# The bias row of an output projection: from an addition on GpSimd to a matmul into the projection's bank

**Profile.** How to read it: one execution, slowest core, us unless ns; L and a number is a source line. 1 busy time by engine, 2 the same in 40 slices (tenths; PEclk the granted TensorE clock), 3 DMA queues, 4 the chain that set the end, 5 groups by cost and what they waited for, 6 DMA issues and landing times.

```text
span 664.6 us, 18905 instructions
## 1 busy us (share of the span) xinstructions
PE 514.2 (77%) x6132; PEld 427.6 (64%) x6133; DVE 504.8 (76%) x1434; ACT 371.4 (56%) x818; POOL 348.9 (53%) x438
## 2 busy tenths in 40 slices
PE   4999999999668999999999500888898898893000
PEld 4877777777557777787787400677787787882000
DVE  2588898889543788899999581787787887874884
ACT  1598999999513788888887400333443444440221
POOL 2278988898620012176555877933433433432564
PEclk8899999999988999999999755889999999997555
DMA  4531322333210000011111162011211111114432
GB/s 153 139 75 49 90 81 83 87 81 87 82 27 13 2 10 19 14 47 42 43 39 40 60 189 75 22 53 48 59 48 52 55 48 55 52 48 123 116 99 61
DMA packets 60663, 42.65 MB, mean 64 GB/s; under 512 B 7472, under 2 KB 56624, under 8 KB 60592
## 3 DMA queue, kind: packets, MB, share of 16 engines
q1 hardware_dynamic: 54204, 31.23, 18.0%
q0 software_dynamic: 4352, 8.95, 4.1%
q10 hardware_dynamic: 2036, 1.52, 0.7%
HBM read 23.29 MB, written 14.20 MB: 56 GB/s over the span
## 4 chain that ended last, share of the span: by engine, by line
PE 41%; DVE 8%; ACT 7%; issue 6%; POOL 4%; DMA 3%; ACTq 0%; DVEq 0%; SPq 0%; POOLq 0%
PE ps_s L954 5%; PE ps_pt L1048 5%; PE ps_pt L1131 4%; ACT prob L409 4%; PE ps_s L1121 3%; PE ps_y L1147 3%; PE ps_o L1147 3%; PE ps_s L1122 2%; PE ps_s L1123 2%; DVE x_all L916 2%; PE ps_y L1146 2%; PE ps_o L1146 2%; POOL packed L536 2%; PE ps_in L1112 2%; ACT tok_t L397 2%
## 5 line engine op out<-in xcount | busy, mean ns | idle before, releaser
L564 POOL DMA_INDIRECT results<-probt,xs_place x72 | 69.0, 958 | 108.0 <-DVE probt L893 103.7
L536 POOL DMA_INDIRECT packed<-x_all,slot_u x64 | 65.4, 1022 | 50.3 <-DMA x_all<-x_all 34.6
L1048 PE MATMUL ps_pt<-shapes,prob 128*128 128x128 f32 x512 | 78.3, 277 | 8.2 <-ACT prob L409 5.9
L464 ACT ACTIVATE x_hi<-ps_in,columns 128x128 fp32r<-128x128 f32 x72 | 32.9, 457 | 80.1 <-PE ps_in L1112 80.1
L1031 PE MATMUL ps_o<-vb,probt 128*64 128x18 f32 x2048 | 71.4, 212 | 7.4 <-DVE res L696 4.1
L470 ACT ACTIVATE h_hi<-ps_pt 128x512 fp32r<-128x512 f32 x72 | 43.0, 597 | 55.9 <-PE ps_pt L1131 55.9
L1031 PEld LDWEIGHTS ps_o<-vb,probt 128*64 128x64 f32 x2048 | 65.0, 138 | 13.9 <-DVE res L696 5.4
L409 ACT ACTIVATE prob<-prob 128x1024 f32<-128x1024 f32 x64 | 67.9, 1062 | 7.9 <-POOL prob L544 7.8
L544 POOL TENSOR_TENSOR prob<-prob,neg_max 128x1024 f32<-128x1024 f32 x32 | 60.8, 1901 | 21.4 <-DVE neg_max L777 21.4
L954 PE MATMUL ps_s<-kx,q_sb 64*64 64x256 f32 x1024 | 70.0, 389 | 0.7 <-DVE prob L780 0.6
L377 ACT ACTIVATE probt<-ps_pt 128x1024 f32<-128x1024 f32 x64 | 65.5, 1024 | 8.2 <-PE ps_pt L1048 6.8
(11 more groups left out here) (163 smaller groups left out, 1378.1 us busy)
## 6 DMA issues: line engine op xcount, KB each, us to landing
xs<-packed SPq DMA_DIRECT2D x72, 64.5 KB, 1.8
w_given<-in_expert_w SPq DMA_DIRECT2D x32, 128.0 KB, 2.3
ctx_in<-in_ctx SPq DMA_DIRECT2D x32, 64.0 KB, 3.0
b_wide<-in_b SPq DMA_DIRECT2D x32, 64.0 KB, 3.2
scratch<-res SPq DMA_DIRECT2D x32, 64.0 KB, 2.4
x_all<-x_all SPq DMA_DIRECT2D x32, 64.0 KB, 1.8
src_all<-scratch SPq DMA_DIRECT2D x8, 256.0 KB, 5.9
prob<-results SPq DMA_DIRECT2D x8, 256.0 KB, 3.7
```

The costliest lines, as they stand in the source:

```text
L536: nc.gpsimd.indirect_dma_start(out=packed, out_offset=bass.IndirectOffsetOnAxis(ap=slot_u[:, c, q:q + 1], axis=0), in_=x_all[:, q, c, :], ...
L564: nc.gpsimd.indirect_dma_start(out=results, out_offset=bass.IndirectOffsetOnAxis(ap=xs_place[:, kp % 4, :], axis=0), in_=y_sb[:, kp % 4, : ...
L1048: m = nc.tensor.transpose(ps_pt[:, h * P:(h + 1) * P], prob[:, p % 2, 2 * h:2 * h + 2, :], ident[:, :])
```

**Old kernel.**

- median of 3 runs: 668.52 us (665.89 to 668.63)
- profiled execution: 666.53 us, span 664.6 us
- PE busy: 514.2 us (77%), 6132 instructions
- PEld busy: 427.6 us (64%)
- DVE busy: 504.8 us (76%), 1434 instructions
- ACT busy: 371.4 us (56%), 818 instructions
- POOL busy: 348.9 us (53%), 438 instructions
- mean granted clock of TensorE: 0.906

**Computes.**

```python
# cross-attention, then x = x + out
ctx = einsum('bhqk,bhkd->bhqd', softmax(scores + decay), V)
out = einsum('bsd,ed->bse', ctx, wo) + bo

# self-attention of the next layer, src = layernorm(x)
ctx = einsum('bhst,tbhd->sbhd', softmax(scores), v)
attn_out = ctx @ out_w.T + out_b
x = layernorm(src + attn_out) * ln1_g + ln1_b       # then the experts
```

**Modification.**

`warm`, a tile of ones that served only for matmuls that keep TensorE busy, is filled with 1/128. In both phases, ahead of the output projection's matmul, a matmul with `warm` as the stationary matrix and `row_add[:, phase, :]` as the moving one opens the bank; the sum over 128 equal rows times 1/128 is the row itself, on all partitions. The projection then accumulates onto it. GpSimd's addition goes, with the semaphore `residual_ready` and VectorE's wait for it.

```diff
@@ gpsimd, ahead of the steps
-            pool.wait_ge(row_ready, 1)
@@ gpsimd, step
-                p = k - 2
-                if live(p, phase):
-                    a = src_all[:, p - NT, :] if phase else x_all[:, p, 0, 0:D]
-                    pool.wait_ge(att["in_done"] if phase else att["xn_ready"], p + 1)
-                    nc.gpsimd.tensor_tensor(a, a, row_add[:, phase, :], ALU.add).then_inc(att["residual_ready"], 1)
@@ vector
-            nc.vector.memset(warm[:, :], 1.0).then_inc(warm_ready, 1)
+            nc.vector.memset(warm[:, :], 1.0 / P).then_inc(warm_ready, 1)
@@ vector, step
-                    dve.wait_ge(att["residual_ready"], p2 + 1)
@@ tensor, step
                 p = k - 3
                 if live(p, phase):
                     pe.wait_ge(att["ot_ready"], p + 1)
-                    nc.tensor.matmul(ps_qk[:, P:2 * P], ot_sb[:, p % 2, :], w_t[:, w + 3, :], start=True, stop=True).then_inc(att["y_done"], 1)
+                    if p == 0:
+                        pe.wait_ge(row_ready, 1)
+                    nc.tensor.matmul(ps_qk[:, P:2 * P], warm[:, :], row_add[:, phase, :], start=True, stop=False)
+                    nc.tensor.matmul(ps_qk[:, P:2 * P], ot_sb[:, p % 2, :], w_t[:, w + 3, :], start=False, stop=True).then_inc(att["y_done"], 1)
```

More of the change, by code:

```diff
@@ L175, in build @@
         handed = [sem(f"handed{n}") for n in range(4)]
-        names = ("x_stats x_mv x_var x_rstd x_shift xn_ready residual_ready in_done in_ready qv_done k_done q_ready kx_ready "
+        names = ("x_stats x_mv x_var x_rstd x_shift xn_ready in_done in_ready qv_done k_done q_ready kx_ready "
                  "v_ready scores_done scores_read max_ready shifted probs_ready pt_done pt_ready pv_done "
```

**After the run.** The kernel now needs 0.93% more time.

The changed kernel takes 673.40 us (672.18 to 674.94, 6 runs) against 667.44 us (665.55 to 668.63, 6 runs): the ratio is 1.0093, 95% interval 1.0071 to 1.0116, so 6.0 us slower. The profiled execution took 673.96 us, span 672.0 us, where the profiled one of before had a span of 664.6 us.

What follows compares the result with a forecast made beforehand. The prediction took TensorE to bound the kernel where the change acts. It added +7 us in the second attention phase and +2 us in the first to 668.5 us, giving 677.5 us, range 671 to 684.

Steps and rivals of the forecast that it cites:

- +7 us in the second phase: Second attention phase: one more fp32 matmul in each tile, nothing running in its shadow, 32 x 0.22 = +7 us.
- Nothing given back by GpSimd's addition in the second phase: Second attention phase: the 0.45 us addition leaving GpSimd was waited for by nobody, so it gives nothing back.
- First phase, +6 us for the matmul and -4 us for the relief, +2 us together: First attention phase: extra TensorE matmuls against GpSimd's 0.43 us addition removed from 14 waited-for tiles, at most 6 us, counted -4.
- Some 6 us of the matmul's 7 show in the first phase: First attention phase: of 32 x 0.22 = +7 us added on TensorE, some 6 us should show.
- The strongest way to the other side: GpSimd's order alone paces the first phase, 6 us return, matmul hidden; only second phase pays: 669.5 us; no separate chance.
- The expert phase and the combination don't change: The expert phase and the combination, outside the two attention phases: no change in time.
- The sum, 677.5 us: Whole kernel: +7 us second phase and +2 us first phase, +9 us on 668.5 us.
- the base: Whole kernel before the change: 668.5 us, the time to which the forecast +9 us was added.

**Why the prediction was right in phase 1 and wrong in phase 0.**

The main cause of the loss is the new matmul on TensorE in the second attention phase. There each tile is one closed chain from TensorE to ScalarE and back; the matmul's two instructions add 0.22 us to it, and the tile goes from 5.00 to 5.23 us. From the first to the last of the phase's 32 exponentials it is 152.1 us before and 158.6 us after, +6.5 us, where the kernel as a whole became 6.0 us slower by its medians. With the change made in that phase alone the kernel is 0.67% slower (0.45 to 0.89%; the full change is 0.93% slower), with the change in the first phase alone it is the same (ratio 0.9988, 0.9964 to 1.0012).

Point by point:

- +7 us in the second phase, 32 times 0.22 us in nobody's shadow: held. The measured 6.5 us lie 0.5 us below, since the first exponentials of the phase come ahead of its first projection.
- Nothing given back by GpSimd's addition in the second phase: held. Without matmul and addition the tile there takes 5.01 us.
- First phase, +6 us for the matmul and -4 us for the relief, +2 us together: this step failed; the phase changed by -0.3 us. The phase, from its first to its last shift of the scores on GpSimd, took 144.9 us before and 144.6 us after. Its two terms were mis-sized, and they don't add. With the addition kept, the matmul costs 4.0 us in that phase (148.9 us). With the addition gone and no matmul, the phase took 143.5 us, 1.4 us less in that one trace (two traces that share an unchanged first phase differ by 0.5 us), and the kernel as a whole gained nothing that can be measured (666.35 us, ratio 0.9992, 0.9976 to 1.0008). On top of that the matmul costs 1.1 us there, not 6.
- What I had missed is what sets the pace of the first phase. I read that the exponential waited for GpSimd in 14 tiles, and counted the addition's 0.43 us as gained in up to all of them. With the addition taken away and no matmul, the exponential still waited for GpSimd in 15 tiles, 6.4 us in all instead of 7.8. The addition did leave GpSimd's order: the step from the shift of an even tile to that of the next, odd tile fell from 5.40 to 5.03 us. But the step back was set by something else: GpSimd's subtraction for the expert weights follows its shift at a fixed distance, VectorE has a tiny operation with two inputs in SBUF ahead of the maximum, and that operation ends only when the subtraction does (130.75 against 130.74 us). Before, it slipped in ahead of the subtraction in every second pair of tiles once the phase had settled, and that step took 3.73 us; with the addition gone the shift and the subtraction come earlier, the operation was caught in each pair, and the step takes 4.47 us. 5.40 + 3.73 + 5.40 + 4.47 and twice 5.03 + 4.47 are both 19.00 us for four tiles: the two gains of 0.37 us went into the one escape of 0.74 us that was lost, and nothing in the runs says that these must be equal. The Trainium skill (SBUF — State Buffer, "Who interferes with whom") describes such a block between a VectorE instruction with two SBUF inputs and a GpSimd instruction that reads SBUF, by order of issue; the traces agree, with ends at most 0.03 us apart in nine pairs in a row.
- That this loop is the limit where neither addition nor matmul is made is shown by taking a link out: with the subtraction left out in every second tile too (half of the weights' low parts stay zero), the tiny operation takes 0.15 us in every pair and two tiles fall from 9.50 to 9.26 us in the one execution there is, though GpSimd had been idle for 1.41 us in just those steps.
- Some 6 us of the matmul's 7 show in the first phase, TensorE being busy for 48.07 of 50 us: failed with the sum above. TensorE went from 48.07 to 49.83 busy us of 50, and the matmul mostly filled idle time that the loop leaves. With the loop taken away in the same way it shows: two tiles take 9.42 us with the matmul, TensorE busy for all 50 of 50 us, and 9.26 without.
- The strongest way to the other side, that the first phase gives all 6 us back: it did not. The relief and the matmul end near zero together.
- The expert phase and the combination don't change: held, 297.6 us before and 297.1 us after from the last exponential of the second phase to the end. Elsewhere there was a change that the sum left out: between the phases the profiled execution lost 3.1 us, with the granted clock at 0.50 and 0.67 of full speed in two windows of 4 us where it had been 0.72 and 1.00. In the four traces with the matmul in the first phase this stretch takes 43.1 to 44.3 us, in the four without it 41.0 to 42.5 us. The new matmuls of the last two tiles run there at the lower of the two clocks (1.2 GHz; the granted clock is 0.50 from 184 to 190 us), each 0.59 us ahead of the projection that follows it, where it is 0.22 us in the phases; why the clock stays low for longer was not settled. Against it the first shift came 1.4 us earlier; that start scattered from 27.6 to 29.4 us over the traces, and no cause is shown.

The sum, 677.5 us, was 4.1 us above the measured 673.4 us, inside the stated range. Some 2.3 us of that are the first phase (+2 forecast, -0.3 measured) and 0.5 us the second; another 1.1 us lie in the base, 668.5 us in the sum and 667.44 us as the median of more runs. That the first phase came out near zero is luck as far as the prediction goes: both of its terms were too large, and they erred in opposite directions.

**What to carry to other kernels.**

Work that was moved here from an engine with idle time to one that closes the chain cost its full 0.22 us in every tile of the second phase, and little in the first, where another loop closed the chain: look, for each phase apart, at which engine the chain comes back to. Where an engine is "waited for", the gain from shortening it is not the count of waits times the saving: follow the loop around once more and ask which other wait has the same period. And where VectorE runs a tiny operation with two SBUF inputs on that loop, compare its end with the ends of GpSimd's operations: the 0.52 us of an operation that takes 0.15 us elsewhere were a wait in disguise here, which the idle times did not show.

**What the runs showed of the hardware.**

VectorE's operation on 128 x 2 numbers took 0.15 us alone, and up to 0.69 us where GpSimd's 0.73 us subtraction on SBUF was running when it came, its end then 0.01 to 0.03 us after the subtraction's. VectorE's larger operation with one input in PSUM and one in SBUF (the keys' masking, 0.74 to 0.75 us in all 64 executions of it) kept its time beside GpSimd's cast and subtraction.
